# Steps 6 and 7 first in every queue, a shorter ranking, and the second pair's output map ahead of the first pair's second spiral half

## The edit

On TensorE the products that carry steps 6 and 7 come ahead of the first pair's spiral transposes and products, and the score product comes ahead of step 5's query product. Two batches of filler transposes, 14 and 8, are put in. The second pair's output map stands between the two spiral halves. The ranking gets its own score by a second small product instead of a mask and a sum, compares in fused operations, and is split in two parts (`router_counts`, `router_select`) placed around step 5's selection. The copy of the last tokens goes from VectorE to ScalarE, the load of the square-root table goes ahead of step 6's mask, and the statistics after the router block are a function of their own.

```diff
 # ScalarE
             gelu(0)
+            act.wait_ge(cols_T, 2)
+            nc.scalar.activation(last_tok[:, :], psB[:, 1, 0:D], ACT.Copy).then_inc(last_tok_made, 1)
+            preload(ACT.Sqrt)
             smix_step(6)
-            preload(ACT.Sqrt)
             u_sqrt(0)
             ln_sqrt(LN_L1, 0)
+            smix_step(7)
             evac_T(T_SPIRAL, 0, 'L1_attn_ln_gamma', 'L1_attn_ln_beta')
-            smix_step(7)
             evac_T(T_WO, 1)
             ln_sqrt(LN_Y, 1)
+            evac_T(T_FFN, 1)
             filtered(0)
+            ln_sqrt(LN_FFN, 1)
             ln_sqrt(LN_MLP, 0)
-            evac_T(T_FFN, 1)
-            ln_sqrt(LN_FFN, 1)
 # VectorE, the ranking
+            def router_counts(pr):
+                dve.wait_ge(score_all, pr + 1)
+                V.tensor_copy(sc_all[:, pr, :], psB[:, 2 + pr, 0:2 * NB + 2]).then_inc(sc_copied, 1)
+                dve.wait_ge(sc_copied, pr + 1)
+                tied, higher = (sc_t[:, n] for n in range(2))
+                for n, t in enumerate((2 * pr, 2 * pr + 1)):
+                    allsc, own = sc_all[:, pr, n * NB:(n + 1) * NB], sc_all[:, pr, 2 * NB + n:2 * NB + n + 1]
+                    V.scalar_tensor_tensor(out=tied[:, t, :], in0=allsc, scalar=own, in1=slot_lt[:, :],
+                                           op0=ALU.is_equal, op1=ALU.mult).then_inc(sc_tied, 1)
+                for n, t in enumerate((2 * pr, 2 * pr + 1)):
...
+                    V.scalar_tensor_tensor(out=higher[:, t, :], in0=allsc, scalar=own, in1=tied[:, t, :],
+                                           op0=ALU.is_gt, op1=ALU.add).then_inc(sc_higher, 1)
             def router_select(pr):
...
-                step(V.tensor_tensor(out=own, in0=allsc, in1=tok2(slot[:, :]), op=ALU.mult))
-                step(V.tensor_reduce(out=sc_self[:, part], in_=own, axis=AX.X, op=ALU.add))
-                V.tensor_tensor(out=higher, in0=allsc, in1=slot2(sc_self[:, part]), op=ALU.is_gt)
-                step(V.tensor_tensor(out=tied, in0=allsc, in1=slot2(sc_self[:, part]), op=ALU.is_equal))
-                step(V.tensor_tensor(out=tied, in0=tied, in1=tok2(slot_lt[:, :]), op=ALU.mult))
-                step(V.tensor_tensor(out=higher, in0=higher, in1=tied, op=ALU.add))
-                step(V.tensor_reduce(out=rank[:, part], in_=higher, axis=AX.X, op=ALU.add))
...
+                V.tensor_reduce(out=rank[:, part], in_=sc_t[:, 1, part, :], axis=AX.X, op=ALU.add).then_inc(ranked, 1)
+                dve.wait_ge(ranked, pr + 1)
+                V.scalar_tensor_tensor(out=keep[:, 2, part], in0=rank[:, part], scalar=TOPK - 0.5, in1=rs[:, part],
+                                       op0=ALU.is_gt, op1=ALU.mult).then_inc(keep_step, 1)
+                V.tensor_scalar(sel[:, part], rank[:, part], TOPK - 0.5, None, ALU.is_lt).then_inc(sel_made, 1)
 # VectorE, the order
             router_scores(0)
+            router_counts(0)
             pick_sequence(5)
+            router_select(0)
             own_sequence(5)
-            router_select(0)
-            dve.wait_ge(cols_T, 2)
-            V.tensor_copy(last_tok[:, :], psB[:, 1, 0:D]).then_inc(last_tok_made, 1)
             s12_step(6)
             ffn_residual(0)
             pick_sequence(6)
+            l1_stats(0)
             own_sequence(6)
             u_norm(0)
             s12_step(7)
-            l1_norm(0)
             pick_sequence(7)
             own_sequence(7)
             y_stats(1)
+            l1_norm(0)
             wo_residual(1)
             ffn_stats(1)
             spiral_residual(0)
+            router_scores(1)
             normalise(LN_MLP, 0, y, u)
-            router_scores(1)
+            router_counts(1)
             router_select(1)
             ffn_residual(1)
+            l1_stats(1)
 # TensorE
             def score_linear(pr):
...
+                M(psB[:, 2 + pr, 2 * NB:2 * NB + 2], ident[:, :], score[:, 2 * pr:2 * pr + 2], start=True, stop=True).then_inc(score_all, 1)
...
             ffn_linear(0)
+            score_linear(0)
             query_step(5)
-            score_linear(0)
...
             s_step(6)
+            pe.wait_ge(vscaled, TILES)
+            stay_warm(psB[:, 3, :], 14)
             query_step(6)
-            pe.wait_ge(vscaled, TILES)
+            s_step(7)
+            stay_warm(psB[:, 3, :], 8)
             after_ln_T(T_SPIRAL, 0, y, un_made, 1)
-            s_step(7)
+            query_step(7)
             pe.wait_ge(diag_made, DH)
             pe.wait_ge(last_tok_made, 1)
+            after_T(T_SPIRAL, 0)
+            after_ln_T(T_WO, 1, y, y_made, STEPS)
             spiral_filter(0, (0,))
-            query_step(7)
-            after_ln_T(T_WO, 1, y, y_made, STEPS)
+            wo_linear(1)
             spiral_filter(0, (1,))
-            wo_linear(1)
+            after_ln_T(T_FFN, 1, h, h1_made, 4)
             pe.wait_ge(sc_copied, 1)
             spiral_back(0)
-            after_ln_T(T_FFN, 1, h, h1_made, 4)
             raw_scores(1)
             ffn_linear(1)
             after_ln_T(T_MLP, 0, u, ln_out[0], OUT_MLP)
```

More of the change, by code:

```diff
@@ L164, in build_tower @@
         sc_rhs = sb("sc_rhs", [P, TILES, NB])
-        sc_t = sb("sc_t", [P, 3, TILES, NB])
-        sc_all = sb("sc_all", [P, TILES, NB])
-        sc_self = sb("sc_self", [P, TILES])
+        sc_t = sb("sc_t", [P, 2, TILES, NB])
+        sc_all = sb("sc_all", [P, PAIRS, 2 * NB + 2])
         rank = sb("rank", [P, TILES])
-        sel = sb("sel", [P, 2, TILES])
+        sel = sb("sel", [P, TILES])
         R = {n: rows[:, j, :] for j, n in enumerate(ROWS)}
@@ L227, in build_tower @@
         sc_copied = sem("sc_copied")
+        sc_tied, sc_higher, ranked = sem("sc_tied"), sem("sc_higher"), sem("ranked")
         hbo_made, wo_done, h1_made = sem("hbo_made"), sem("wo_done"), sem("h1_made")
@@ L1048, in router_scores @@
                 V.tensor_tensor(out=sc_rhs[:, part, :], in0=slot2(score[:, part]), in1=tok2(slot[:, :]), op=ALU.mult).then_inc(score_rhs, 1)
+            def router_counts(pr):
[8 more added lines that the diff above has]
+                for n, t in enumerate((2 * pr, 2 * pr + 1)):
+                    allsc, own = sc_all[:, pr, n * NB:(n + 1) * NB], sc_all[:, pr, 2 * NB + n:2 * NB + n + 1]
+                    dve.wait_ge(sc_tied, t + 1)
+                    V.scalar_tensor_tensor(out=higher[:, t, :], in0=allsc, scalar=own, in1=tied[:, t, :],
+                                           op0=ALU.is_gt, op1=ALU.add).then_inc(sc_higher, 1)
@@ L1064, in router_select @@
[L1064 to L1067, removed]
+                dve.wait_ge(sc_higher, 2 * pr + 2)
+                V.tensor_reduce(out=rank[:, part], in_=sc_t[:, 1, part, :], axis=AX.X, op=ALU.add).then_inc(ranked, 1)
@@ L1078, in ffn_residual, with l1_stats @@
                 dve.wait_ge(gelu_done, pr + 1)
+                dve.wait_ge(sel_made, pr + 1)
                 for t in (2 * pr, 2 * pr + 1):
                     dve.wait_ge(kept, t + 1)
-                    V.scalar_tensor_tensor(out=h[:, t, :], in0=g_act[:, t, :], scalar=sel[:, 0, t:t + 1], in1=h[:, t, :],
+                    V.scalar_tensor_tensor(out=h[:, t, :], in0=g_act[:, t, :], scalar=sel[:, t:t + 1], in1=h[:, t, :],
                                            op0=ALU.mult, op1=ALU.add).then_inc(h2_made, 1)
+            def l1_stats(pr):
                 dve.wait_ge(h2_made, 2 * pr + 2)
@@ L1523, in score_linear @@
                 M(psB[:, 2 + pr, 0:2 * NB], same_seq[:, :], sc_rhs[:, 2 * pr:2 * pr + 2, :].rearrange("p t j -> p (t j)"),
-                  start=True, stop=True).then_inc(score_all, 1)
+                  start=True, stop=True)
+                M(psB[:, 2 + pr, 2 * NB:2 * NB + 2], ident[:, :], score[:, 2 * pr:2 * pr + 2], start=True, stop=True).then_inc(score_all, 1)
             def spiral_filter(pr, parts=range(DH)):
```

## What the kernel has to compute

```python
# attention, by head: q, k1, v1, k2, v2 projections, then
S1 = einsum('bhnd,bhne->bhde', k1, v1) / n;  S2 = einsum('bhnd,bhne->bhde', k2, v2) / n
S12 = S1 * S2
out = y1*g1 + y2*g2 + y3*g3 + y4*g4          # y1 = q@S1*v2m, y3 = q@S2*v1m, y4 = q@S12
h = h + layernorm(out) @ Wo.T + bo
# routed block: the 6 of 8 tokens of a sequence with the highest scores
x = layernorm(h)
scores = einsum('bld,d->bl', x, w_router); _, top_idx = top_k(scores, 6)
ffn = x.at[batch, top_idx].set(gelu(x[top_idx] @ w_block))      # the others keep x
h = h + ffn
# second layer
x = layernorm(h); u = layernorm(x) * gamma + beta
x1 = spiral_conv(u) + x                        # causal convolution over the 8 tokens
h = h + silu((layernorm(x1) * gamma + beta) @ w1 + b1) @ w2 + b2 + x1
h = h + layernorm(h) @ CB.T * (SCB / 127) + bias
```

## The kernel as it stood

| what | before |
|---|---|
| median of runs, us | 247.67 |
| profiled execution: its own time / its span, us | 248.6 / 246.9 |
| PE, DVE, ACT, POOL busy share of the span | 88%, 63%, 44%, 23% |
| step 6's mask ends on ACT, at us | 165.56 |
| step 6's selection frees the next state product, at us | 170.72 |
| step 7's result is in the last tile, at us | 182.04 |
| first MLP product of the first pair starts, at us | 198.39 |

### Its profile

How to read it: one execution, slowest core, us unless ns; L and a number is a source line. 1 busy time by engine, 2 the same in 40 slices (tenths; PEclk the granted TensorE clock), 3 DMA queues, 4 the chain that set the end, 5 groups by cost and what they waited for, 6 DMA issues and landing times.

```text
span 246.9 us, 4832 instructions
## 1 busy us (share of the span) xinstructions
PE 216.1 (88%) x2014; PEld 175.1 (71%) x2014; DVE 155.5 (63%) x292; ACT 108.7 (44%) x193; POOL 56.5 (23%) x102
## 2 busy tenths in 40 slices
PE   6869999999996999789798999952974989998994
PEld 6869998888885888676365456732663878897872
DVE  1405984999999999998565675678236170233214
ACT  0533676374266456313565129851312096117511
POOL 5000080000030000003895248960032000422011
PEclk9979999999999999999999999996599569999999
DMA  6999999999700000450000000000000000000101
GB/s 249 284 253 346 235 224 315 243 240 197 213 1 0 3 0 0 145 194 3 0 4 3 3 3 3 4 3 0 3 3 0 0 1 3 0 0 0 46 0 42
DMA packets 8559, 20.15 MB, mean 82 GB/s; under 512 B 1224, under 2 KB 6489, under 8 KB 7002
## 3 DMA queue, kind: packets, MB, share of 16 engines
q1 hardware_dynamic: 8503, 19.82, 29.9%
q10 hardware_dynamic: 34, 0.02, 0.0%
HBM read 19.31 MB, written 0.52 MB: 80 GB/s over the span
## 4 chain that ended last, share of the span: by engine, by line
PE 56%; DVE 22%; ACT 10%; DMA 5%; issue 5%; SPq 0%; ACTq 0%; DVEq 0%
PE psA L1305 9%; DMA region_x<-in_x 5%; PE psA L1414 5%; PE psA L1354 4%; PE psA L1552 4%; PE psA L1493 4%; DVE region_raw L816 3%; PE psA L1478 3%; PE psB L1552 3%; PE psA L1661 3%; PE psB L1293 3%; DVE trees L830 2%; PE psB L1534 2%; DVE trees L816 2%; ACT region_raw L562 2%
## 5 line engine op out<-in xcount | busy, mean ns | idle before, releaser
L1305 PE MATMUL psA<-region_wT,region_xT 128*128 128x256 f32 x256 | 60.7, 380 | 0.0
L1305 PEld LDWEIGHTS psA<-region_wT,region_xT 128*128 128x128 f32 x256 | 46.5, 191 | 5.1
L830 DVE TENSOR_TENSOR trees<-region_xT 128x1024 f32<-128x1024 f32 x16 | 19.0, 1219 | 12.7 <-ACT region_xT L549 12.7
L549 ACT ACTIVATE region_xT<-psB 128x512 f32<-128x512 f32 (+3 forms) x36 | 18.0, 545 | 19.3 <-PE psB L1293 19.3
L486 POOL TENSOR_TENSOR region_xT<-region_xT,mask_seq 128x512 f32<-128x512 f32 x8 | 8.8, 1129 | 50.0 <-DVE region_xT L983 50.0
L562 ACT ACTIVATE region_raw<-region_raw 128x2048 f32<-128x2048 f32 x8 | 15.3, 1917 | 9.6 <-DVE region_raw L864 9.6
L864 DVE SCALAR_TENSOR_TENSOR region_raw<-blocksum,region_xT 128x2048 f32<-128x2048 f32 x8 | 18.5, 2354 | 0.2
L816 DVE TENSOR_TENSOR region_raw<-region_raw 128x2048 f32<-128x2048 f32 (+2 forms) x12 | 16.8, 1400 | 0.3
L1293 PE MATMUL psB<-ident,region_x 128*128 128x128 f32 x96 | 14.7, 295 | 2.6 <-DMA region_x<-in_x 2.6
L678 ACT ACTIVATE trees<-psA,mask_head 128x512 f32<-128x512 f32 x16 | 10.1, 684 | 13.8 <-PE psA L1478 13.8
L1293 PEld LDWEIGHTS psB<-ident,region_x 128*128 128x128 f32 x96 | 12.8, 153 | 4.3 <-DMA region_x<-in_x 2.8
(11 more groups left out here) (214 smaller groups left out, 409.7 us busy)
## 6 DMA issues: line engine op xcount, KB each, us to landing
region_x<-in_x SPq DMA_DIRECT2D x5, 1024.0 KB, 16.0
region_raw<-in_L_tok_conv_w SPq DMA_DIRECT2D x4, 1024.0 KB, 13.1
diag_space<-in_x SPq DMA_DIRECT2D x2, 1024.0 KB, 19.6
region_raw<-in_L_attn_w SPq DMA_DIRECT2D x2, 1024.0 KB, 6.3
region_x<-in_x SPq DMA_DIRECT2D x1, 960.0 KB
proj_space<-in_L_tok_proj_w SPq DMA_DIRECT2D x1, 768.0 KB, 15.0
region_raw<-in_L_attn_Wk SPq DMA_DIRECT2D x2, 256.0 KB, 8.4
region_raw<-in_L_attn_Wv SPq DMA_DIRECT2D x2, 256.0 KB, 8.7
```

Of the source, the lines that this page charges most:

```text
L549: last = nc.scalar.activation(dst[:, g0:g1, :, 0:n1], src[:, g0:g1, :, 0:n1], ACT.Copy)
L830: made = tree(V.tensor_tensor(out=buf[:, 4 * half:4 * half + 4, :], in0=xT[:, i % 2, k:k + 4, :], in1=xT[:, i % 2, k + 4:k + 8, :], op=op))
L1305: last = M(psA[:, i % 2, 0:D], xT[:, i % 2, 2 * q + k, dh * P:(dh + 1) * P], wT[:, 2 * q + k, dh, :], start=(q == 0 and k == 0 and dh == 0 ...
```

## On the chip

Run time went down by 3.7%.

The changed kernel took 239.16 us (238.3 to 240.49), the kernel before 248.25 us beside it: a ratio of 0.9628, 95% interval 0.9542 to 0.9714, faster. A second set of runs gave 239.12 us beside 248.82, a ratio of 0.958 (0.9501 to 0.9659).

The account below looks back on a forecast made before the run. The prediction took one chain hopping between TensorE, ScalarE and VectorE, in which TensorE waits and then loses clock, to bound the kernel. Gains of about 9.4 us, less 0.8, gave 239.0 us, range 236.5 to 243.0.

Parts of the forecast that it names:

- Step 6's scaling behind the ranking: Step 6's state scaling waited on VectorE for the ranking after the mask ended; running the ranking earlier saves about 1.5 us.
- Step 6's query product at full clock: On TensorE in step 6, the query product returns from 1.53 us to step 5's 1.07 us: 0.5 us.
- Step 7's state product ahead of the spiral transposes: On TensorE, step 7's state product need not wait for the spiral transposes, from 170.72 to 173.57: 2.8 us.
- At full clock: Step 7's state product on TensorE takes 1.44 us at full clock, not 2.31: 0.9 us.
- The spiral half out of the step: In step 7, the 3.63 us spiral half between state and query product becomes mask and scaling, about 2.2: 1.4 us.
- a spiral half still precedes the output map: Before the second pair's output map one spiral half remains after the change, so that is even.
- The router block: The router block's product at full clock takes 1.83 us instead of 3.62, with smaller savings beside it: 2.3 us.
- The first MLP products: First pair's MLP: products also held by the SiLU at 201.91, so a faster clock buys only idle time; nothing gained.
- The 0.8 us taken off: Deduction: some 2 us idle at the first MLP products may cost clock; GpSimd's addition may stall the ranking up to 1 us.
- The way to the other side: Clock falls in new gaps, fillers and ranking delay steps 6 and 7; ends near 248.5 us; within 2%: 0.11.

## Review

### Why the prediction was right, and where a step of it missed

The main cause is TensorE's half clock together with the waits that let it fall. Before, TensorE stood idle for 4.3, 2.5 and 2.8 us in three places between 160 and 200 us. The granted clock was 0.50 from 170 to 175 us, around the second idle, and again from 195 to 200, behind the third:

```profile
195.00:200.00 5.00, 4.04 (x14) 3.31 (x13) 2.19 (x14) 2.75 (x5) 0.00 (x0) 0.50 0.00 2
```

So step 6's query product, step 7's state product, a spiral half, the router block's product and the first MLP products ran wholly or mostly at half speed. Three kernels lead from one end to the other, in the stretch from step 4's selection to the second MLP products. It took 51.88 us before. With filler transposes alone it took 46.44, which is 5.44 for the clock. With the new ranking and VectorE order added, and what goes with them on the other engines, it took 44.11, which is 2.33; that kernel has its own number of fillers, but the granted clock is 1.00 throughout in both. With TensorE's and ScalarE's new order added it took 41.61, which is 2.50. So between these traces the clock is the largest share, about half, and shorter waits in the queues are the rest. Timed runs show the price of the clock too: two kernels of the old order that differ in 32 filler transposes only took 245.8 us (0.9901 of the kernel before) and 241.7 us (0.9689), with intervals that do not overlap.

- **The total** was forecast at 239.0 us and measured at 239.16. That it came this close is partly luck, as misses cancel. Between the traces, steps 6 and 7 gave 7.0 us of the 7.1 forecast, the router block 1.5 of 2.3, the first MLP products 1.26 where nothing was counted, and the 0.8 taken off for new idle and a stalled ranking did not come: 9.71 in the whole stretch against 8.6. Besides, the kernel before took 248.25 us beside it, not the 247.67 that the forecast started from.
- **Step 6's scaling behind the ranking** was put at about 1.5 us. It started 12.20 us after step 4's selection and now starts after 10.45: 1.75. With the old twelve-step ranking in the new place it started after 11.62, so 1.17 of this is the shorter ranking with its second score product.
- **Step 6's query product at full clock**, 0.5 us, came as said: 1.53 to 1.07 us. It needed the new VectorE order, though. In the kernel before with fillers alone it was as short, and yet the selection behind it started no earlier (14.53 us after step 4's selection against 14.51), because statistics stood ahead of it on VectorE.
- **Step 7's state product ahead of the spiral transposes**, 2.8 us: it waited from 170.72 to 173.57 us and now from 170.18 to 170.32. **At full clock**, 0.9: 2.31 to 1.50 us.
- **The spiral half out of the step**, 1.4 us: from the end of the state product to the query product, 3.63 became 2.21 us. Step 7's result was complete 26.52 us after step 4's selection before and is now after 19.51: 7.0 us, where these terms add up to 7.1. That a spiral half still precedes the output map held too.
- **The router block**, 2.3 us: in the profiled execution the clock fell here once more (0.76 between 185 and 190 us) and the product took 2.68 us instead of 3.62, not the 1.83 forecast, so that from the output map's end to the end of the transposes for the MLP only 10.41 - 8.92 = 1.5 us were gained. In a second execution, at a granted clock of 1.00, it was 10.41 - 8.35 = 2.1. The term was too large, by 0.2 or 0.8 us.
- **The first MLP products** are the step that failed, a gain put at nothing. They were said to be held by the SiLU on ScalarE as well, so that a faster clock there would buy only idle time. But the MLP has eight chunks, and only from the fifth on has TensorE to wait for a SiLU, which frees a PSUM bank. The eight chunks leave 32 records in the trace, so the eight records in the 3.75 us at half clock are two of them, not four. When the first SiLU ran, at 201.91 us, TensorE was behind it, held by its own clock. From the first MLP product to the second ones, 207.40 - 198.39 = 9.01 us became 199.27 - 191.52 = 7.75: 1.26 us gained. Only now does the SiLU hold TensorE, for 0.34 us. Below are the chain before, with the fifth chunk at 203.95, and the timeline of the changed kernel, with the fifth chunk at 195.55:

```profile
198.39 3.75 PE psA L1552 x8
202.14 1.81 PE psB L1552 x8
203.95 1.73 PE psA L1552 x8
...
207.40 4.32 PE psA L1414 x20
```

```profile
191.52 1.97 PE L1568 MATMUL psA<-region_wT,region_raw 128*128 128x256 f32 x8 [0.56 <-ACT region_wT L639]
...
195.55 1.99 PE L1568 MATMUL psA<-region_wT,region_raw 128*128 128x256 f32 x8 [0.34 <-ACT region_xT L706]
```

- **The 0.8 us taken off** for an idle of 2 us ahead of the SiLU and a stalled ranking was not needed: the idle was 0.34 us, and the ranking was stalled for 1.1 us beside GpSimd's addition, but the row update behind it ended at 166.95, before step 6's mask at 167.5.
- **The way to the other side**, a clock that falls in the new gaps, is real: without the fillers the changed kernel took 242.45 us, with step 6's query product at 1.53 and step 7's state product at 2.38 us again. That gives back a third of the gain by the medians and somewhat over half by the ratios (0.983 against 0.9628 and 0.958), not all of it.

Open: the sizes of the three steps. By the ratios of timed runs, 0.9902 with fillers alone, 0.9689 with the new ranking and VectorE order added and 0.958 for the changed kernel, they are 2.4, 5.3 and 2.7 us, where the traces have 5.44, 2.33 and 2.50. Runs of the kernel before vary in their granted clock, so that the clock is the largest of the three in a typical run is not shown. How the middle step divides between the ranking and VectorE's order is not shown either, beyond the 1.17 us above.

### What to carry to other kernels

Where TensorE waits for other engines in a chain of small products, read the granted clock in windows of that chain and compare the same product's duration at two places: a product of 1.07 us that takes 1.53 elsewhere with the granted clock down shows that an earlier idle is paid twice. First take the queue entry away that makes the engine wait, then fill the rest of the gap with work that nothing reads; here each alone gained less than both (ratios of 0.983 and 0.9902, against 0.9628). And count what a group of records stands for before saying that another engine holds it up.

### What the runs showed of the hardware

In the changed kernel without fillers the granted clock fell with an idle of 2.23 us that followed shorter ones (0.71 between 165 and 170 us, 0.60 between 170 and 175). With 14 and 8 filler transposes in the same places it was 1.00 in both windows. The length of an idle alone does not decide: in the kernel before with fillers alone, TensorE stood idle for 2.51 us ahead of the second pair's output map, and every window from 175 to 190 us shows 1.00. The changed kernel lost the clock at the router block in one execution (0.76 between 185 and 190 us, after an idle of 1.26 us and products of one column) and kept it in the other, after an idle of 1.27 us. The Trainium skill, "TensorE: Matmul & The Clock Gate", section "What's actually happening", says that the throttled state is the default and that recent activity of the engine releases it; the traces agree, as transposes that nothing reads kept the clock at 1.00, which was worth 2.3 to 2.9 us in the stretch (44.49 against 42.17 and 41.61).

A small VectorE operation lasted as long as the GpSimd addition that ran beside it. Timeline of the changed kernel, with the same operation for the second pair, where GpSimd was at rest:

```profile
164.63 1.27 POOL L477 TENSOR_TENSOR region_x<-region_x,rows 128x512 f32<-128x512 f32 x1
164.63 1.29 DVE L1074 SCALAR_TENSOR_TENSOR keep<-rank,rs 128x2 f32<-128x2 f32 x1
...
192.09 0.16 DVE L1074 SCALAR_TENSOR_TENSOR keep<-rank,rs 128x2 f32<-128x2 f32 x1
```

Two elements per partition took 1.29 us instead of 0.16. The Trainium skill, "SBUF — State Buffer", section "Who interferes with whom", says that a VectorE instruction with two SBUF inputs contends with a GpSimd instruction that reads SBUF, and calls the port pair that they share "an exclusive lock"; the 1.29 beside 1.27 us agree.
